# Transposing tokens and row maxima in 32x32 blocks on VectorE with DMA placement, in the attention part of a fused attention and MLP layer

## What was changed

Tokens of sequences 2 to 7: DVE transposes each half (512 tokens) of the normalised tokens in 32x32 blocks in one instruction into `xb`; SP then moves the blocks to their places in `xt` with 16 DMAs per half, each of 32 partitions by 4 pieces of 32 floats (128 bytes). The PE transposes and ACT's copies of them are left out for these sequences.

Row maxima of sequences 1 to 7: `row_max` is padded to 32 columns, transposed by DVE in blocks into `row_max_t`, and SP puts them in the row with 4 DMAs. The sign of the row moves to the constant row of ones in `lat_l1`. SP issues, per step, 16 DMAs, 16 DMAs and the 4 of the row, in this order.

Order: on PE the two latent products of the next sequence open the step, and the first wait of the score products is for the 4 DMAs of the row. The maxima's products come earlier among the others, so that four attending products lie between the maximum products of the last two chunks and the next step. On DVE, statistics of the first normalisation and the residual (`add_x1`) move behind the joined maxima. On ACT and GpSimd the small operations are reordered to match.

```diff
...
-            row_max = sb("row_max", [P, 2, NT], F32, one)
+            row_max = sb("row_max", [P, 2, 32], F32, one)
+            xb = sb("xb", [P, NT, C], F32, one)
...
+            def move_xt(b, h):
+
+
+                sp.wait_ge(xb_ready, HALVES * (b - 2) + h + 1)
+                sp.wait_ge(lat_done, HALVES * b)
+                xt_blocks = xt[:, h * BANK:(h + 1) * BANK].rearrange("p (t k s) -> p t k s", k=QUADS, s=Q)
+                for k in range(QUADS):
+                    for c in range(QUADS):
+                        sp.dma_start(xt_blocks[c * Q:(c + 1) * Q, :, k, :],
+                                     xb[k * Q:(k + 1) * Q, h * GT:(h + 1) * GT, c * Q:(c + 1) * Q]
+                                     ).then_inc(xt_moved[h], 16)
+
+            def move_max_row(b):
+
+                sp.wait_ge(max_joined, b + 1)
+                row = lat_hm[b % 2][R:R + 1, :].bitcast(F32).rearrange("o (t k s) -> o t k s", k=QUADS, s=Q)
+                for k in range(QUADS):
+                    sp.dma_start(row[:, :, k, :], row_max_t[k * Q:k * Q + NT, :]).then_inc(max_row_ready, 16)
+
+            for b in range(B - 1):
+                if b + 2 < B:
+                    move_xt(b + 2, 0)
+                    move_xt(b + 2, 1)
+                move_max_row(b + 1)
...
             def join_max(b):
                 v.wait_ge(max_ready, NMX * (b + 1))
                 two = slice(GT, NT)
-                v.tensor_tensor(row_max[:, 0, two], row_max[:, 0, two], row_max[:, 1, two],
-                                ALU.max).then_inc(max_joined, 1)
+                ins = v.tensor_tensor(row_max[:, 0, two], row_max[:, 0, two], row_max[:, 1, two], ALU.max)
+                if b == 0:
+                    ins.then_inc(max_joined, 1)
+                else:
+                    st.then(ins)
+                    if b > 1:
+                        v.wait_ge(max_row_ready, 16 * QUADS * (b - 1))
+                    v.transpose(row_max_t[:], row_max[:, 0, :]).then_inc(max_joined, 1)
+
+            def transpose_blocks(b, h):
+
+                v.wait_ge(xn_ready, HALVES * b + h + 1)
+                if b > 2:
+                    v.wait_ge(xt_moved[h], 16 * QUADS * QUADS * (b - 2))
+                s = slice(h * GT, (h + 1) * GT)
+                v.transpose(xb[:, s, :].rearrange("p t c -> p (t c)"),
+                            xn[b % 3][:, s, :].rearrange("p t c -> p (t c)")).then_inc(xb_ready, 1)
...
@@ -724,31 +774,34 @@
             def prep_step(b):
 
                 n = b + 1
+                lo_lat(n, 0)
                 if b + 2 < B:
-                    ln1_stats(b + 2, 0)
-                    ln1_variance(b + 2, ln1_stats(b + 2, 1))
-                else:
+                    ln1_scale(b + 2)
+                if b > 0:
+                    last = post_stats(b - 1, range(2, NG))
+                lo_lat(n, 1)
+                take_max(n, 0, 1)
+                if b > 0:
+                    post_variance(b - 1, last)
+                take_max(n, 2, 3, 4, 5)
+                if b + 2 < B:
+                    transpose_blocks(b + 2, 0)
+                take_max(n, 6, 7, 8, 9)
+                if b + 2 < B:
+                    transpose_blocks(b + 2, 1)
+                take_max(n, 10, 11)
+                join_max(n)
+                post_stats(b, range(0, 2))
+                if b > 0:
+                    add_x1(b - 1)
+                if b + 3 < B:
...
             def latents(b, h):
-                pe.wait_ge(xt_ready, HALVES * b + h + 1)
-                if b >= 2:
-                    pe.wait_ge(o_ready, NG * (b - 2) + 3 + h)
+                if b < 2:
+                    pe.wait_ge(xt_ready, HALVES * b + h + 1)
+                else:
+                    pe.wait_ge(xt_moved[h], 16 * QUADS * QUADS * (b - 1))
+                    pe.wait_ge(o_ready, NG * (b - 2) + 1 + h)
                 pe.matmul(ps_prep[:, h, :], w_basis_x[:], xt[:, h * BANK:(h + 1) * BANK],
...
@@ -978,7 +1037,10 @@
                 j, q, end = chunks[n]
                 if n == 0 or n == FIRST:
                     h = n // FIRST
-                    pe.wait_ge(max_row_ready, HALVES * b + h + 1)
+                    if b == 0:
+                        pe.wait_ge(first_row_ready, h + 1)
+                    else:
+                        pe.wait_ge(max_row_ready, 16 * QUADS * b)
                     pe.wait_ge(hm_ready, HALVES * b + h + 1)
...
             def step(b):
 
                 n = b + 1
+                latents(n, 0)
+                latents(n, 1)
                 if b > 0:
                     scores(b, 0)
                     scores(b, 1)
-                    pe.wait_ge(xt_ready, HALVES * n + 1)
-                    project(b - 1, 2, 0)
-                    pe.wait_ge(xt_ready, HALVES * n + 2)
-                    project(b - 1, 3, 1)
+                    project(b - 1, 2, ps_max[:, 0, :])
+                    project(b - 1, 3, ps_max[:, 1, :])
                     scores(b, 2)
                     scores(b, 3)
-                    latents(n, 0)
                     attend(b, 0)
-                    latents(n, 1)
+                    attend(b, 1)
                     scores(b, 4)
-                    attend(b, 1)
-                    scores(b, 5)
                     attend(b, 2)
                     attend(b, 3)
                 else:
-                    latents(n, 0)
-                    latents(n, 1)
                     scores(b, 4)
-                    scores(b, 5)
                 max_scores(n, 0, 1)
+                scores(b, 5)
+                max_scores(n, 2)
                 attend(b, 4)
+                max_scores(n, 3)
                 scores(b, 6)
-                max_scores(n, 2)
+                max_scores(n, 4)
                 attend(b, 5)
-                max_scores(n, 3)
-                project(b, 0, 0)
-                project(b, 1, 1)
+                max_scores(n, 5)
+                project(b, 0, ps_prep[:, 0, :])
                 scores(b, 7)
-                max_scores(n, 4)
+                max_scores(n, 6)
                 attend(b, 6)
-                max_scores(n, 5)
+                max_scores(n, 7)
+                project(b, 1, ps_prep[:, 1, :])
+                max_scores(n, 8)
                 scores(b, 8)
                 attend(b, 7)
-                max_scores(n, 6)
+                max_scores(n, 9)
                 scores(b, 9)
-                max_scores(n, 7)
+                max_scores(n, 10)
                 attend(b, 8)
                 scores(b, 10)
-                max_scores(n, 8)
+                max_scores(n, 11)
                 scores(b, 11)
-                max_scores(n, 9)
                 attend(b, 9)
-                max_scores(n, 10, 11)
-                if b + 2 < B:
-                    pe.wait_ge(o_ready, NG * b + 1)
-                    transpose_x(b + 2, 0)
-                pe.wait_ge(max_joined, n + 1)
-                lay_max(n, 0, ps_max)
-                lay_max(n, 1, ps_max)
-                if b + 2 < B:
-                    pe.wait_ge(o_ready, NG * b + 2)
-                    transpose_x(b + 2, 1)
                 attend(b, 10)
                 attend(b, 11)
...
```

More of the change, by code:

```diff
@@ L56, in layer_kernel @@
     NG = NT // OT
+    Q = 32
+    QUADS = P // Q
     W1, W2, WH1, WH2, W3 = 0, 1, 2, 2 + KC, 2 + 2 * KC
@@ L77, in layer_kernel @@
         mask_own = sb("mask_own", [P, BANK], BF16)
+        row_max_t = sb("row_max_t", [P, 32])
         max_junk = sb("max_junk", [P, 2, BANK], BF16)
@@ L189, in layer_kernel @@
         max_row_done = sem("max_row_done")
+        first_row_ready = sem("first_row_ready")
         max_row_ready = sem("max_row_ready")
+        xb_ready = sem("xb_ready")
+        xt_moved = [sem(f"xt_moved{h}") for h in range(HALVES)]
         scores_done = sem("scores_done")
@@ L318, in _ @@
                                        base=BANK - P, pattern=[[-1, BANK]], channel_multiplier=1))
-            st.then(pool.memset(lat_l1[0][R:R + 1, :].bitcast(F32), 1.0))
-            pool.memset(lat_l1[1][R:R + 1, :].bitcast(F32), 1.0).then_inc(consts_ready, 1)
+            st.then(pool.memset(lat_l1[0][R:R + 1, :].bitcast(F32), -1.0))
+            st.then(pool.memset(row_max[:], 0.0))
+            pool.memset(lat_l1[1][R:R + 1, :].bitcast(F32), -1.0).then_inc(consts_ready, 1)
             pool.wait_ge(consts_ready, 1)
@@ L369, in _ @@
                 causal(0, j)
+            rstd1(2)
             for b in range(B):
+                if b + 1 < B:
+                    copy_hm(b + 1, 0)
                 if b > 0:
@@ L381, in _ @@
                 if b + 1 < B:
-                    copy_hm(b + 1, 0)
                     copy_hm(b + 1, 1)
@@ L386, in _ @@
                 causal(b, 4)
-                for k in w_at[b]:
-                    lo_weights(k)
                 causal(b, 5)
@@ L391, in _ @@
                 causal(b, 7)
+                for k in w_at[b]:
+                    lo_weights(k)
+                if b + 3 < B:
+                    rstd1(b + 3)
```

(101 more changed lines are left out.)

## The computation

```python
latent = hidden @ W_basis.T                       # (B, T, 64)
v = hidden @ W_v.T + b_v                          # 16 heads, all with the same weights of attention
scores = einsum('bqr,bkr->bqk', latent, latent) * (1.0 / sqrt(R))
scores = where(causal, scores, -inf)
att = softmax(scores)
out = einsum('bqk,bhkd->bhqd', att, v).reshape(B, T, C) @ W_o.T + b_o
...
x = x + layernorm(attention(layernorm(x)))
x = x + layernorm(mlp(layernorm(x)))              # silu gate, two gelu layers, down
```

## The kernel as it stood

| | before |
|---|---|
| median of 3 runs, lowest to highest | 561.12 us, 558.91 to 562.28 |
| the profiled execution: time, span | 562.68 us, 560.8 us |
| PE busy, share of the span | 523.9 us, 93% |
| DVE busy | 404.6 us, 72% |
| ACT busy | 417.6 us, 74% |
| PE's idle before `lay_max` (L972), for the joined maxima (L690) | 5.7 us, 6 times, longest 1.4 us |
| of 98 to 122 us: PE, DVE, ACT busy | 23.14, 17.97, 17.57 us of 24 |
| a DMA of 256 KB from SBUF to `out`, from issue to landing (median) | 2.3 us |
| share of PE in the chain that ended last | 83% |

### Profiler output for the unedited kernel

The page is one execution under the profiler, slowest core; times in us unless marked ns, Lnnn a source line. Parts: engine busy times, 40 slices in busy tenths (PEclk is TensorE's granted clock), DMA queues, the critical chain, the costliest instruction groups (busy, mean ns, idle before and its releaser), DMA issues.

```text
span 560.8 us, 7724 instructions
## 1 busy us (share of the span) xinstructions
PE 523.9 (93%) x2324; PEld 398.1 (71%) x2324; DVE 404.6 (72%) x1158; ACT 417.6 (74%) x729; POOL 132.3 (24%) x160
## 2 busy tenths in 40 slices
PE   5788998998998978999999999999999999999993
PEld 3456666666665656888887888888888888888782
DVE  3676687686686946867967967976977877876744
ACT  3276767767764558897897887887987988888862
POOL 5223542543543202011211201202202102112021
PEclk9999999999999979999999999999999999999997
DMA  6630000000000000000000000000000000000001
GB/s 189 234 97 2 2 1 0 1 2 0 1 1 1 0 3 2 0 0 20 19 0 19 3 15 19 0 19 19 0 19 19 0 19 19 0 19 19 0 20 38
DMA packets 19096, 11.75 MB, mean 21 GB/s; under 512 B 897, under 2 KB 17666, under 8 KB 19074
## 3 DMA queue, kind: packets, MB, share of 16 engines
q1 hardware_dynamic: 19074, 11.48, 6.8%
HBM read 7.28 MB, written 4.19 MB: 20 GB/s over the span
## 4 chain that ended last, share of the span: by engine, by line
PE 83%; DVE 7%; POOL 3%; ACT 3%; issue 2%; DMA 1%; POOLq 0%; SPq 0%
PE ps_h L1172 41%; PE ps_yt L1004 9%; PE ps_g L1172 5%; PE ps_y L1172 5%; PE ps_u L1172 5%; PE ps_prep L950 3%; PE ps_prep L1017 3%; PE ps_s L986 2%; PE ps_s L988 2%; PE ps_max L966 2%; POOL w_lo L362 2%; DVE row_max L684 1%; PE ps_max L972 1%; DVE max_junk L680 1%; PE ps_y L1222 1%
## 5 line engine op out<-in xcount | busy, mean ns | idle before, releaser
L1172 PE MATMUL ps_h<-h_hi,w_hi 128*128 128x512 f32 x512 | 204.5, 399 | 1.7 <-ACT h_full L542 1.1
L1172 PE MATMUL ps_h<-h_lo,w_hi 128*128 128x512 f32 x512 | 202.2, 395 | 0.0
L1172 PEld LDWEIGHTS ps_h<-h_hi,w_hi 128*128 128x128 f32 x512 | 96.2, 188 | 25.8 <-DVE h_lo L789 1.7
L1172 PEld LDWEIGHTS ps_h<-h_lo,w_hi 128*128 128x128 f32 x512 | 96.3, 188 | 22.0
L356 POOL TENSOR_TENSOR ln_rstd<-ln_var,minus_half 128x8 f32<-128x8 f32 (+1 forms) x19 | 27.9, 1468 | 246.8 <-DVE ln_var L250 246.8
L783 DVE SCALAR_TENSOR_TENSOR h_full<-ps_u,scales,gate 128x512 f32<-128x512 f32 x64 | 47.7, 748 | 48.8 <-ACT gate L531 48.7
L1004 PE MATMUL ps_yt<-probs,xa 128*128 128x512 f32 (+1 forms) x192 | 78.3, 504 | 2.9 <-POOL probs L345 2.8
L542 ACT ACTIVATE h_full<-ps_h,scales 128x512 f32<-128x512 f32 x64 | 44.1, 689 | 31.1 <-PE ps_h L1172 22.6
L435 ACT ACTIVATE probs<-ps_s 128x512 f32<-128x512 f32 (+1 forms) x96 | 45.5, 493 | 24.7 <-PE ps_s L988 23.7
L794 DVE TENSOR_TENSOR h_lo<-h_full,h_hi 128x512 fp32r<-128x512 f32 x64 | 44.0, 702 | 17.8 <-ACT h_hi L547 17.8
L799 DVE TENSOR_TENSOR h_lo<-h_full,h_hi 128x512 fp32r<-128x512 f32 x64 | 43.6, 685 | 16.8 <-ACT h_hi L558 16.8
(11 more groups left out here) (111 smaller groups left out, 936.7 us busy)
## 6 DMA issues: line engine op xcount, KB each, us to landing
out_dram<-x_sb SPq DMA_DIRECT2D x16, 256.0 KB, 2.3
x_sb<-x_dram SPq DMA_DIRECT2D x7, 512.0 KB, 3.7
w_raw<-w_mlp_t_dram SPq DMA_DIRECT2D x1, 2816.0 KB, 12.0
x_sb<-x_dram SPq DMA_DIRECT2D x2, 256.0 KB, 3.1
w_basis<-w_basis_dup_t_dram SPq DMA_DIRECT2D x1, 64.0 KB, 3.1
w_v_sb<-w_v_dram SPq DMA_DIRECT2D x1, 64.0 KB
w_o_sb<-w_o_t_dram SPq DMA_DIRECT2D x1, 64.0 KB
w_vx<-b_v_dram SPq DMA_DIRECT2D x1, 0.5 KB
```

The source lines that it names most:

```text
L1172: ins = pe.matmul(bank, w[:, chunk, cols], h[:, k, :], start=(k == 0 and n == 0), stop=(k == len(weights) - 1 and n == len(passes) - 1))
```

## A guess before measuring

SyncE's line of DMA issues was to set the step, with PE idling some 10 us in it. Forecast: 561 + 44 (six longer steps) - 2 (seventh step) + 8 (clock) = 611 us, range 588 to 636 us.

## Measured

Run time went up by 17.3%.

| | before | after |
|---|---|---|
| median | 560.92 us (4 runs) | 658.12 us (4 runs, 657.1 to 658.94) |
| ratio, with its 95% interval | | 1.1734, 1.1696 to 1.1772 |
| profiled execution: time, span | 562.68, 560.8 us | 658.69, 657.0 us |
| PE busy | 523.9 us, 93% | 540.1 us, 82% |
| VectorE's joins of the maxima, mean of the six intervals from the second join to the last | 21.4 us (51.50 to 179.96) | 37.2 us (50.09 to 273.50) |

The kernel became 17% slower. A join is the operation with which VectorE completes the maxima of a sequence, once per step. The six intervals between joins take 223.4 - 128.5 = 95 us more, which is nearly all of the 97 us.

A forecast was written before the change was run, and what follows sets the result against it.

The forecast's parts named there:

- The step that failed: On SyncE's queue: an issue takes 0.43 us and the next starts after 0.48 us, whatever its size.
- The line of a step: On SyncE's queue: 16 + 16 + 4 issues in a step, 36 x 0.48 = 17.3 us, the maxima's four last.
- The second term: A step's head, before the queue can start: 8.5 us to maximum 5's product plus 1.2 us for DVE, 9.7 us.
- The 1 to 2 us per step put down for the clock: On PE: 9 us idle in a step lowers the granted clock, adding 1 to 2 us per step, about 8 us together.
- The landing: At the end of SyncE's line: about 2 us until the last DMA lands, after a 256 KB store's 2.3 us.
- The step before: The unchanged kernel's step, almost wholly through PE: 21.7 us, against 29 us forecast after the change, 7.3 us more.
- The seventh step: The step with only the row's four DMAs and no tokens' DMAs: it gains 2 us.
- The strongest way to the other side: On SyncE: issues in a row several times as fast, 3 us saved partly, 550 us; chance of over 0.5% faster 0.08.
- The removed work: On PE's chain per step: maxima's transposes 1.03 us, tokens' 2 x 0.44 us, wait about 1 us; 3 us in all.

## Looking back

### Why the prediction was wrong, though its mechanism was right

The main cause of the 97 us is SyncE's serial issuing of DMAs: 74 to 79 us of them go when the tokens' DMAs are left out or cut to a quarter of their number. The change gives a step 32 DMAs for the tokens' blocks and 4 for the row of maxima, one behind the other in one queue, and PE can't start the next sequence's scores before the last one has landed. A tokens' issue lasts 0.60 us and the next begins 0.65 us after its start, whether it names 32 pieces or 128. With the data of each DMA cut to a quarter and the number kept, the kernel took 655.4 us (658.1 as changed). With the pieces kept and the tokens' DMAs cut from 32 to 8 per step (which leaves out the move of blocks to other partitions) it took 579.3 us. With the tokens transposed by PE again it took 583.9 us. Before, it took 560.9 us.

Point by point:

- Direction and mechanism: the prediction said that a line of 36 issues would set the step and PE would idle for some 10 us in it. The trace shows the line, and PE waits for the tokens 76.6 us over six steps, almost 13 us each.
- The step that failed is the price of one issue. The prediction took 0.48 us from start to start, from two 64 KB loads from DRAM at the kernel's start, and wrote "whatever its size"; its two rows have one size and could not show that. The independence of size held for the new copies (0.59 to 0.64 us for 32 to 512 pieces), but the price did not carry over: 0.65 us from start to start for the copies within SBUF and 0.69 us for those of the row. The line of a step takes 23.9 us on average, where 17.3 were forecast: 6.6 us per step, 40 us in six.
- The second term is the rest of the step, from the first scores to the first issue: 9.7 us were forecast, 12.2 measured on average. 1.4 us of the 2.5 is the clock: the same work took 10.75 us at a granted clock of 1.00, when PE was kept busy with unused products, and in one step 12.44 us at 0.76. The 1 to 2 us per step put down for the clock were right; the work itself, 10.75 us at the full clock, was forecast 1 us too short. With about 8 us already in the sum for the clock, the term was short by another 7 us (2.5 x 6 = 15).
- The landing was too large: about 2 us were forecast, and from the end of SyncE's last issue to the scores it was 1.1 us, 5 us less in six steps.
- The step before was taken as 21.7 us, one of its longer intervals (from the operation that completes the maxima of one sequence to that of the next), where the mean is 21.4: 2 us more. The seventh step was to gain 2 us; behind the last of these operations the kernel takes 383.5 us where it took 380.8, and up to the first that the change touches it takes 1.4 us less than before: 3 us more together than forecast. 611 + 40 + 7 - 5 + 2 + 3 = 658 us.
- The range reached up to 636 us. It allowed for a longer line by about 4 us per step and had no row of an issue of the new kind, so its upper end was too near. The trace of before already had slower issues on this queue, 0.50 us for another 64 KB load and 0.58 us for one of 2,816 KB.
- The strongest way to the other side, issues several times as fast in a row, did not occur: 32 in a row start 0.65 us apart.
- What the prediction did not see: the other reordering costs time as well. With the tokens back on PE, 23 us of the 97 stayed. PE then waited 12.1 us for GpSimd's causal masks. GpSimd's power for the next normalisation stood at the end of its list, ahead of them, and waited for VectorE's statistics; with the tokens on PE and the power put back behind the first two masks of a step the kernel took 571.4 us, 12.5 us less. In the changed kernel PE waits only 2.0 us for masks; that its long waits for DMAs cover the rest was not tested. Of the last 11 us the trace shows two sources, the row's way through four issues (PE still waits 7.9 us for it in seven steps, and steps on that path take 21.8 us, 21.4 before) and the residual on VectorE behind the joined maxima (steps on that path take 23.1 us and more); no run separates them.
- What stays untested: PE's two latent products now open the step and wait for the tokens, and the four issues of the row stand behind the tokens' 32, though in one step of the trace the maxima were joined 14.6 us before those four began. Whether later latent products, or the row's issues first, would hide the line, no run shows.

The removed work was real but small: 1.03 us and 0.88 us of transposes per step, and the wait for the joined maxima of about 1 us. The route that took its place is 23.5 to 24.5 us long.

On the fixed cost of a DMA: the Trainium skill, page "DMA: Bandwidth & Descriptors", section "Anatomy of one DMA", gives about 2.0 us for setup and completion on GpSimd's path. On SyncE's queue the trace shows 1.8 us from issue to landing for the tokens' blocks, which is near it. The same section lists, for that path, the sequencer's dispatch with about 50 ns; whoever sized SyncE's line by that would get 36 x 0.05 = 1.8 us, an estimate from the page, where the trace has 23.5 us. The measurement decides.

On the transpose: the Trainium skill, page "VectorE: DVE Perf Modes", section "The three transpose paths", says that VectorE transposes 32x32 blocks only. The trace agrees in what the change needs: the block transpose of a half, four tiles, took 0.71 us on VectorE, where four full transposes on PE took 0.44 us, and each half then needs 16 DMAs more to put its blocks in place.

### What to carry to other kernels

Count the DMAs of a step and multiply by the time from start to start of the issuing queue, before asking about bytes: here 36 issues made a line of 23.5 us while the DMA engines were 14% busy. Take that time from issues of the same kind if the trace has any, and widen the range if it has none. When work is moved to later places on an in-order engine, look at what stands behind it there: a wait put ahead of small operations that PE needs cost 12.5 us once PE's larger wait was away.

### What was not expected of the hardware

- The price of a DMA issue on SyncE follows its size little: 0.38 us for a 256 KB store to DRAM, 0.43 us for loads of 0.5 KB and of 64 KB (0.33 us for another of 0.5 KB, 0.50 us for another of 64 KB, 0.58 us for one of 2,816 KB), 0.59 to 0.64 us for copies within SBUF with 32 to 512 pieces of 128 bytes, and 0.63 us for 8 pieces of the row. What in the form of a DMA makes the difference was not tried.
- Filling PE for only a part of its wait won nothing: with PE filled until 2.5 us before the tokens came, and a further 1.5 us of waiting behind the latent product, the next stretch was granted 0.78; with the fill running up to that product it was granted 1.00.
